# Direct tile-to-tile moves and a reordered hand-over between the spectral products and the first inverse transform

**Trace summary.** The page is one execution under the profiler, slowest core; times in us unless marked ns, Lnnn a source line. Parts: engine busy times, 40 slices in busy tenths (PEclk is TensorE's granted clock), DMA queues, the critical chain, the costliest instruction groups (busy, mean ns, idle before and its releaser), DMA issues.

```text
span 884.5 us, 19981 instructions
## 1 busy us (share of the span) xinstructions
PE 774.6 (88%) x7794; PEld 535.7 (61%) x7794; DVE 549.7 (62%) x1752; ACT 390.4 (44%) x586; POOL 428.7 (48%) x422
## 2 busy tenths in 40 slices
PE   0788999999998966667699999999999999999995
PEld 0577778887885845556355555655556565565552
DVE  5997898888502322222137777767777676777666
ACT  0454555545620100000026556565655655665664
POOL 0786778777810000000015556555655655655765
PEclk9977999989956988888699999999999999999999
DMA  9798998989799999999695587686776777675542
GB/s 347 274 326 295 315 296 281 297 291 312 251 323 418 378 417 420 408 416 406 222 262 176 195 293 233 225 286 214 261 252 227 239 265 244 230 267 198 202 168 119
DMA packets 126735, 248.76 MB, mean 281 GB/s; under 512 B 8370, under 2 KB 83762, under 8 KB 114610
## 3 DMA queue, kind: packets, MB, share of 16 engines
q1 hardware_dynamic: 122946, 242.48, 77.5%
q10 hardware_dynamic: 3696, 5.01, 1.6%
HBM read 176.03 MB, written 71.43 MB: 280 GB/s over the span
## 4 chain that ended last, share of the span: by engine, by line
PE 25%; POOL 25%; issue 17%; DVE 15%; DMA 15%; ACT 2%; SPq 0%; ACTq 0%; POOLq 0%; DVEq 0%
POOL arena L554 14%; DMA arena<-in_w_spec 11%; POOL l_r L546 10%; DVE ln_st L1133 6%; DVE gn_st L1086 6%; PE ps L619 5%; PE ps L603 4%; PE ps L699 3%; PE ps L585 3%; PE ps L796 2%; PE ps L805 1%; DMA arena<-in_x 1%; PE ps L667 1%; PE ps L831 1%; PE ps L854 1%
## 5 line engine op out<-in xcount | busy, mean ns | idle before, releaser
L546 POOL TENSOR_TENSOR l_r<-l_w,minus_half 128x8 f32<-128x8 f32 x64 | 105.4, 1647 | 373.8 <-DVE l_w L1125 373.8
L554 POOL TENSOR_TENSOR arena<-arena 128x1024 f32<-128x1024 f32 x63 | 149.5, 2373 | 3.2 <-ACT arena L1030 3.1
L1008 ACT ACTIVATE arena<-ps,gn_cur 128x1024 f32<-128x1024 f32 x64 | 71.3, 1115 | 145.6 <-PE ps L805 145.6
L1238 DVE TENSOR_TENSOR arena<-ps,arena 128x1024 f32<-128x1024 f32 x64 | 78.4, 1225 | 90.0 <-PE ps L854 89.7
L796 PE MATMUL ps<-arena,skip_s 128*128 128x512 f32 x256 | 121.2, 596 | 5.0 <-issue 3.8
L1133 DVE BATCH_NORM_STATS2 ln_st<-ps 128x6 f32<-128x128 f32 x512 | 108.0, 282 | 26.1 <-PE ps L585 26.1
L699 PE MATMUL ps<-arena,extra 128*16 128x128 f32 x2048 | 83.0, 322 | 39.4 <-DMA arena<-in_w_spec 36.0
L1253 DVE BATCH_NORM_STATS2 l_st<-ps 128x6 f32<-128x128 f32 x512 | 107.1, 283 | 0.0
L913 ACT ACTIVATE extra<-ps 128x512 f32<-128x512 f32 x128 | 76.3, 596 | 69.5 <-DVE ln_st L1133 68.8
L699 PEld LDWEIGHTS ps<-arena,extra 128*16 128x16 f32 x2048 | 69.2, 114 | 53.2 <-DMA arena<-in_w_spec 38.9
L585 PE MATMUL ps<-c_ident,arena 128*128 128x128 f32 x512 | 79.6, 306 | 22.4 <-POOL arena L493 22.0
(11 more groups left out here) (80 smaller groups left out, 1089.2 us busy)
## 6 DMA issues: line engine op xcount, KB each, us to landing
arena<-in_x SPq DMA_DIRECT2D x63, 1024.0 KB, 6.2
arena<-in_w_spec SPq DMA_DIRECT2D x11, 4224.0 KB
out_dram<-arena SPq DMA_DIRECT2D x63, 512.0 KB, 3.4
arena<-spec_x SPq DMA_DIRECT2D x32, 512.0 KB, 7.1
spec_x<-arena SPq DMA_DIRECT2D x126, 128.0 KB, 3.4
spec_x<-arena SPq DMA_DIRECT2D x62, 256.0 KB, 2.7
arena<-in_w_spec SPq DMA_DIRECT2D x15, 1024.0 KB, 22.0
arena<-spec_x SPq DMA_DIRECT2D x8, 1024.0 KB
```

What stands on the lines that cost most here:

```text
L546: nc.gpsimd.tensor_tensor(l2_r[i % 2][:, :], l2_w[i % 2][:, 3, :], minus_half[:, :], ALU.pow)\
L554: nc.gpsimd.tensor_tensor(ob[i % 2], r2[i % 2], xb[:, k * STEP:(k + 1) * STEP], ALU.add)\
L1238: nc.vector.tensor_tensor(rr[i % 2], banks(6 if last and n < B * STEPS - 1 else 2, 2), g[i % 4], ALU.add).then_inc(s_r, 1)
```

**Timings so far.**

| | before |
|---|---|
| median of 3 runs | 883.28 us |
| profiled execution, own time | 886.34 us |
| its span | 884.5 us |
| TensorE (PE) busy | 774.6 us, 88% |
| VectorE / GpSimd / ScalarE busy | 549.7 / 428.7 / 390.4 us |
| moved by the transfers | 248.76 MB, mean 281 GB/s |
| mean granted TensorE clock | 0.923 |

**Task.**

```python
def _sht(x):                       # forward spherical harmonic transform
    xf = rfft(x, axis=-1) * (2 * pi / NLON)
    return einsum('bckm,mlk->bclm', xf, PCT_FWD)

def _isht(f):                      # inverse
    xk = einsum('bclm,mlk->bckm', f, PCT)
    return irfft(xk, n=NLON, axis=-1, norm='forward')

def block(x):                      # x is group-normalised over 32 groups first
    xf = _sht(_ln_ch(x, ln1_g, ln1_b))
    w = w_spec_r + 1j * w_spec_i   # (128, 128, 32, 32)
    yf = einsum('bihw,oihw->bohw', xf[:, :, :32, :32], w)
    y = _isht(pad(yf)) + _conv1x1(x, skip_w, skip_b)
    y = gelu(y)
    z = _conv1x1(gelu(_conv1x1(_ln_ch(y, ln2_g, ln2_b), fc1_w, fc1_b)), fc2_w, fc2_b)
    return gelu(y + z)

out = x + block(group_norm(x))
```

**Modification.** For chunks 12 to 15 the first sample's terms go straight from the product tile to yt, 2 x 4 small transfers a chunk, without spec_y. Chunks 12 to 14 have product tiles of their own in space that x_spec has done with (`kept`), and their spec_y stores for the other samples are made later, together with chunk 15's, on ScalarE's queue. Chunks 12 to 14 are inverted inside chunk 15's product, ahead of its last weight piece, which is smaller. The spectrum is turned without chunk 15's lines, and these are then loaded into z_t by themselves. Step 1's skip products are made ahead, in banks 6 and 7, and the next sample's inverse slices move from steps 1 to 4 to steps 2 to 5 of the first sample. The first weight piece of chunk 3 is loaded earlier, and fewer warming matmuls are run.

```diff
+KEPT = SLOTS - 1
+LAST_PIECES = ((0, 8), (8, 20), (20, 28), (28, TERMS))
...
+        kept = spectra[:, 0:KEPT * 9 * C].rearrange("p (j k) -> p j k", j=KEPT)
...
+        def last_chunk_rows():
+
+            per = LAT // 2 // TURNS
+            return (z_t[CHUNKS - 1:128:CHUNKS, 0:per * C].rearrange("p (n o) -> p n o", o=C),
+                    scratch[0].rearrange("(n a j o) -> a n j o", a=8, j=CHUNKS, o=C)[:, 0:per, CHUNKS - 1, :])
+
+        def product_tile(j):
+
+            return kept[:, j - (CHUNKS - SLOTS), :] if CHUNKS - SLOTS <= j < CHUNKS - 1 else ys[j % 2]
+
+        def straight_rows(j, q, r):
+
+            t0, t1 = QUARTERS[q]
+            return (yt[64 * r + t0:64 * r + t1, j, :],
+                    product_tile(j)[32 * q + B * r:32 * q + B * r + 1, 0:(t1 - t0) * C])
+
+        def kept_rows(q):
+
+            t0, t1 = QUARTERS[q]
+            return (spec_y[:, CHUNKS - SLOTS:CHUNKS - 1, t0:t1, :].rearrange("p j t o -> p j (t o)"),
+                    kept[32 * q:32 * q + 16, :, 0:(t1 - t0) * C])
...
+            sp.wait_ge(s_leg, 2 * B - 3)
+            load_piece(3, 3, 0)
...
-            load_weights(3, 3)
+            for k in range(1, 4):
+                load_piece(3, 3, k)
...
-            for e in range(2):
-                sp.wait_ge(s_yo[e], 64 * (CHUNKS // 2 - e))
-            for r in range(2):
-                dst, src = product_rows(0, r, CHUNKS - SLOTS, CHUNKS - 1)
-                sp.dma_start(dst, src).then_inc(s_yt1, 16)
+            park_chunks(CHUNKS - SLOTS, CHUNKS - 1, s_zd3, 1, s_zo)
+            sp.wait_ge(s_zo, 32 * SLICES)
+            turn_spectrum(0, 0)
             sp.wait_ge(s_ya, CHUNKS)
             sp.wait_ge(s_yd, CHUNKS)
-            for q in (2, 3):
-                dst, src = chunk_rows(CHUNKS - 1, q)
-                sp.dma_start(dst, src).then_inc(s_yo[1], 16)
-            park_chunks(CHUNKS - SLOTS, CHUNKS - 1, s_zd3, 1, s_zo3)
-            sp.wait_ge(s_yo[1], 64 * CHUNKS // 2)
-            dst, src = product_rows(0, 0, CHUNKS - 1, CHUNKS)
-            sp.dma_start(dst, src).then_inc(s_yt, 16)
+            for q in range(4):
+                dst, src = straight_rows(CHUNKS - 1, q, 0)
+                sp.dma_start(dst, src).then_inc(s_straight[1], 16)
+            sp.wait_ge(s_zo3, 16)
+            turn_spectrum(1, 0)
             load_pixels(0, 1)
-            park_chunks(CHUNKS - 1, CHUNKS, s_zd, SLICES, s_zo)
-            sp.wait_ge(s_zo3, 32)
-            sp.wait_ge(s_zo, 32 * SLICES)
-            for k in range(TURNS):
-                turn_spectrum(k, 0)
-                if k == 0:
-                    load_products(1)
+            turn_spectrum(2, 0)
+            sp.wait_ge(s_rest, 128)
+            load_products(1)
             load_pixels(0, 2)
+            turn_spectrum(3, 0)
             load_pixels(0, 3)
...
             def product(j, e, slot, loaded, first, real=0):
...
-                    if last and blk in (0, 2, 4, 6):
-                        pe.wait_ge(s_wp[blk // 2], 16)
+                    for k, (t0, _) in enumerate(LAST_PIECES):
+                        if last and 4 * blk == t0:
+                            if k == len(LAST_PIECES) - 1:
+                                pe.wait_ge(s_zd, SLICES - 1)
+                                pe.wait_ge(s_straight[0], 128 * (SLOTS - 1))
+                                inverse_chunks(CHUNKS - SLOTS, CHUNKS - 1, 6).then_inc(s_il3, 1)
+                            pe.wait_ge(s_wp[k], 16)
...
             def sum_y(b, i, first):
...
+                at = 6 if first and i == 1 else 0
                 if first and i == 0:
                     pe.wait_ge(s_zd, 2)
-                else:
+                elif first and i == 2:
+                    pe.wait_ge(s_g1, 1)
+                elif not (first and i == 1):
                     pe.wait_ge(s_g1, b * STEPS + i)
...
                 if first and i == 0:
-                    stay_warm(2, 5)
+                    lats = xb[:, STEP:2 * STEP].rearrange("p (k e l) -> p e k l", e=2, l=LON)
+                    pe.wait_ge(s_zd3, 1)
+                    for e in range(2):
+                        nc.tensor.matmul(banks(6 + e, 1), skip_s[:, :], lats[:, e, :, :], start=True, stop=False)
+                    stay_warm(2, 1)
                 if i % 2 == 0:
                     pe.wait_ge(s_zx[i // 2], 16 * b + 16)
+                    if first and i == 0:
+                        pe.wait_ge(s_zn, 16)
...
-                    if not last and first <= i < SLICES + first:
-                        inverse_slice(b + 1, i - first, False)
+                    if not last and 2 * first <= i < SLICES + 2 * first:
+                        inverse_slice(b + 1, i - 2 * first, False)
...
             product(CHUNKS - 1, 1, SLOTS - 1, CHUNKS // SLOTS, False, MODES)
-            pe.wait_ge(s_zd, SLICES - 1)
-            pe.wait_ge(s_yt1, 32)
-            inverse_chunks(CHUNKS - SLOTS, CHUNKS - 1, 6).then_inc(s_il3, 1)
-            stay_warm(2, 5)
+            stay_warm(2, 3)
             pe.wait_ge(s_ya, CHUNKS)
             pe.wait_ge(s_yd, CHUNKS)
-            pe.wait_ge(s_yt, 32)
+            pe.wait_ge(s_straight[1], 128)
             inverse_chunks(CHUNKS - 1, CHUNKS, 4).then_inc(s_il, 1)
...
-                store_chunk(j, range(2 if j == CHUNKS - 1 else 4))
+                if j < CHUNKS - SLOTS:
+                    store_chunk(j)
+                else:
+                    act.wait_ge(s_ya, j + 1)
+                    act.wait_ge(s_yd, j + 1)
+                    for q in range(4):
+                        for r in range(j == CHUNKS - 1, 2):
+                            dst, src = straight_rows(j, q, r)
+                            nc.scalar.dma_start(dst, src).then_inc(s_straight[j == CHUNKS - 1], 16)
...
+            act.wait_ge(s_zx[0], 16)
+            act.wait_ge(s_zd, SLICES)
+            nc.scalar.dma_start(scratch[0].rearrange("(p r j o) -> p r j o", p=128, r=2, o=C)[:, :, CHUNKS - 1, :],
+                                z_lat.rearrange("p (r j) o -> p r j o", r=2)[:, :, CHUNKS - 1, :]).then_inc(s_zo3, 16)
+            act.wait_ge(s_zo3, 16)
+            dst, src = last_chunk_rows()
+            nc.scalar.dma_start(dst, src).then_inc(s_zn, 16)
+            for q in range(4):
+                dst, src = kept_rows(q)
+                nc.scalar.dma_start(dst, src).then_inc(s_rest, 16)
+                dst, src = chunk_rows(CHUNKS - 1, q)
+                nc.scalar.dma_start(dst, src).then_inc(s_rest, 16)
```

More of the change, by code:

```diff
@@ L63, in build @@
         extra = sb("extra", 2 * COMP * C // 2 + CHUNKS * TERMS)
-        x_spec = sb("x_spec", CHUNKS * 2 * B * TERMS).ap()\
-            .rearrange("p (j r s t) -> p j r s t", j=CHUNKS, r=2, s=B)
+        spectra = sb("x_spec", CHUNKS * 2 * B * TERMS)
+        x_spec = spectra.ap().rearrange("p (j r s t) -> p j r s t", j=CHUNKS, r=2, s=B)
+        kept = spectra[:, 0:KEPT * 9 * C].rearrange("p (j k) -> p j k", j=KEPT)
         wt = [arena[:, s * WEIGHTS:(s + 1) * WEIGHTS].rearrange("p (t r o) -> p t r o", t=TERMS, r=2)
@@ L203, in build @@
         s_wp = [sem(f"s_wp{k}") for k in range(4)]
+        s_straight = [sem(f"s_straight{k}") for k in range(2)]
+        s_rest = sem("s_rest")
         s_ya = sem("s_ya")
@@ L213, in build @@
         s_yt0 = sem("s_yt0")
-        s_yt1 = sem("s_yt1")
         s_yt2 = sem("s_yt2")
@@ L224, in build @@
         s_zx = [sem(f"s_zx{k}") for k in range(TURNS)]
+        s_zn = sem("s_zn")
         s_y = sem("s_y")
@@ L284, in wave_rows @@
                      s_fo[k // 2 % 2]) for r2 in range(2)]
+        def last_chunk_rows():
+            per = LAT // 2 // TURNS
+            return (z_t[CHUNKS - 1:128:CHUNKS, 0:per * C].rearrange("p (n o) -> p n o", o=C),
+                    scratch[0].rearrange("(n a j o) -> a n j o", a=8, j=CHUNKS, o=C)[:, 0:per, CHUNKS - 1, :])
         def product_rows(b, r, j0, j1):
             return yt[64 * r:64 * r + TERMS, j0:j1, :], spec_y[b + B * r, j0:j1, :, :].rearrange("j t o -> t j o")
+        def product_tile(j):
+            return kept[:, j - (CHUNKS - SLOTS), :] if CHUNKS - SLOTS <= j < CHUNKS - 1 else ys[j % 2]
         def chunk_rows(j, q):
             t0, t1 = QUARTERS[q]
-            return spec_y[:, j, t0:t1, :].rearrange("p t o -> p (t o)"), ys[j % 2][32 * q:32 * q + 16, 0:(t1 - t0) * C]
+            return spec_y[:, j, t0:t1, :].rearrange("p t o -> p (t o)"), product_tile(j)[32 * q:32 * q + 16, 0:(t1 - t0) * C]
+        def straight_rows(j, q, r):
[6 more added lines that the diff above has]
+                    kept[32 * q:32 * q + 16, :, 0:(t1 - t0) * C])
         block = ctx.enter_context(nc.Block())
@@ L391, in _ @@
             sp.dma_start(inv_p, inv_legendre).then_inc(s_ip, 16)
-            for k, (t0, t1) in enumerate(PIECES):
+            for k, (t0, t1) in enumerate(LAST_PIECES):
                 sp.dma_start(wt[SLOTS - 1][:, t0:t1, :, :], w_spec[CHUNKS - 1, :, t0:t1, :, :],
@@ L437, in sample @@
                     store_step(b, i)
```

(112 more changed lines are left out.)

**Estimate beforehand.** Transfers were taken to limit from 250 to 415 us, TensorE from 474 us, with a serial chain between. Gains of 2 + 8 + 1.9 less 3 made 9 us off 883.28: 874 us, range 866 to 882.

**Outcome.** Change in run time: +1.1%.

The changed kernel takes 894.19 us (median of 6 runs, 891.12 to 895.79) against 883.14 us (6 runs); the ratio is 1.011, 95% interval 1.0085 to 1.0136. It is slower, by about 9.7 us at that ratio (the medians themselves lie 11 us apart; the ratio is used throughout). The profiled executions have spans of 894.0 and 884.5 us.

What follows compares the result with a forecast made beforehand.

Steps and rivals of the forecast that it cites:

- The late terms: First sample's step 2: sample 1's terms, behind eight late stores, land near 447 us, wanted near 442; 3 us lost.
- the held product: Sign of a slower end: in-line wait for chunk 14's copies holds the last product; with late stores, about 889 us.
- a loss of over 1%: Outcome case for the whole kernel: slower by over 1%, chance 0.05.
- The bridge from the last product to the first inverse DFT: From 425.9 to 446.27 us: 20.3 us shrinks to about 12.2, a gain of 8 us.
- ScalarE's table load: It ran in a gap at 431.47 us and can come late too; no size given.
- Net 2 us gained ahead of the last product: Before the last product: less store traffic, earlier loading and fewer products, less 1 to 2 us of waiting; 2 us gained.
- The 2.0 us of store traffic: Ahead of the last weights, chunks 12 to 14 skip spec_y: 3 x 264 KB at 406 GB/s, about 2.0 us.
- the earlier weight piece: Piece 0 of chunk 3 may fill idle transfers near 260 us: another 0 to 2 us.
- Step 1's skip products made ahead: Behind the first inverse DFT, these products come off TensorE's busy start: about 1.9 us gained.

**Why the prediction was wrong.**

(Steps are counted from 0; the bridge is the way from the end of chunk 14's product to step 3's inverse DFT of the first sample; sample 1 is the second sample.)

The main cause: sample 1's terms arrive too late for step 2 of the first sample, because the spec_y stores of chunks 12 to 14, which used to run among the weights, were moved behind chunk 15's last lines, in front of that load. With these stores alone put back among the weights, and everything else of the change kept, the kernel took 887.04 us, a ratio of 1.0014 to the kernel before, where the whole change has 1.011 (894.19 us): 8.5 of the 9.7 us. In the trace the bridge fell from 57.18 to 48.07 us, and in it TensorE's wait for these terms from 9.28 to 3.77 us.

Point by point:

- **The late terms were forecast to cost 3 us; this is the step that failed worst.** They were put at 447 us with step 2 wanting them at 442. They landed at 461.3 us and were wanted at 452. From the issue of the first late store to the landing of the last went 14.1 us (440.85 to 454.96), because eight stores with 1.06 MB share the transfers with the pixels and the turned spectrum, and the load, 6.01 us, can start only behind them. The chain also started later than was forecast: the sum put the first inverse DFT at about 436 us (425.9 - 2 + 12.2), and it came at 444.66 us. The prediction named this chain, together with the held product, as the way to a slower kernel, at 889 us; that lay outside its range of 866 to 882 us, and a loss of over 1%, which is what came, had 5 in 100.

- **The clock behind the wait was left out; its term stood at nothing.** TensorE idled for 9.3 us, and the granted clock over the next 8.5 us was 0.54, that is near the lower level of 1.2 GHz; the work from sample 1's inverse to step 3's inverse DFT took 8.99 us. With ten warming matmuls in the wait, which itself stayed at 9.9 us, the clock was 1.00 (2.4 GHz), the same work took 5.28 us, and the ratio fell from 1.011 to 1.0063, about 4 us. With the stores back among the weights a wait of 3.77 us still stood, the granted clock behind it was 0.65 and the same work took 7.86 us; warming matmuls in that wait were not tried. The Trainium skill, "TensorE: Matmul & The Clock Gate", Part 1, describes this gate as throttled by default and released by activity; by that rule a wait costs more than its length, and the traces with and without the warming matmuls agree.

- **The bridge from the last product to the first inverse DFT was forecast to shrink from 20.3 to 12.2 us; it took 16.0** (428.6 to 444.66). The ten warming matmuls did leave the chain, and the first sample's terms did become small transfers. But chunk 15's direct copies took 7.0 us and not 4.5 (429.58 to 436.54; SyncE's half was issued only from 431.16 us, behind a turn of the spectrum), and the load of the last chunk's lines into place took 4.5 us and not 2.5 (440.14 to 444.66). The store was sized right (2.23 us for 2.1).

- **ScalarE's table load was named as possibly late and put at nothing; it was late.** It stood behind the eight stores' issues and began at 445.81 us, and TensorE waited 1.55 us for the GELU behind it. With four of the stores gone from there it began at 439.04 us, and the wait was 0.31 us.

- **Net 2 us gained ahead of the last product: it was lost there instead.** Chunk 15's product ends 15.4 us after chunk 14's, where it was 10.4. It was held by the direct copies of chunk 14, 5.95 us of idle TensorE; the step had allowed 1 to 2 us. Putting the inverse of chunks 12 to 14 behind the product brought chunk 15's inverse from 21.5 to 14.7 us after chunk 14's product where the load of sample 1's terms did not wait for the late stores, and from 21.8 to 16.9 where the stores were back among the weights, but the first inverse DFT moved by 1.4 to 2.3 us only, since the spectrum's turn then came last (waits of 4.56 and 5.53 us). So the direct copies and their place explain why the forecast gain did not come (an argument from the traces: the times of these runs do not separate), and hardly why the kernel became slower. The 2.0 us of store traffic and the earlier weight piece could not be seen: chunk 14's product ended 2.27 us earlier in the trace, but among the eight traces it ended between 408.2 and 415.5 us, most of that with no difference in the code ahead of it.

- **Step 1's skip products made ahead were forecast to take 1.9 us off: near.** From the first to step 2's inverse DFT it took 6.35 us against 9.02; the inverse slice of 1.06 us that moved out of there is part of it, and the 1.6 us left are put down to the skip products by subtraction only; no run changed them alone.

- **A small term was missed:** the inverse slices of sample 1 went from steps 1 to 4 to steps 2 to 5. In step 1 they had lain in the ramp; in step 5 one (1.06 us) stands in a step that TensorE fills. From step 3 to the end the seven traces of changed kernels take 423.4 to 424.1 us, against 422.69. That the slice is the reason is argued, not tested.

Run against run, the sum is this: the direct route and the skip products together left the first steps where they were (the first inverse DFT 31.40 us after chunk 14's product, against 30.74), and the late stores, with the cold clock behind the wait that they cause, made 8.5 of the 9.7 us that the kernel lost. What stays open: with the stores back among the weights the ratio is 1.0014 and with the inverse behind the product as well 0.9993, both with intervals that hold 1, so whether the rest of the change helps at all is not settled. What the landing of the small copies waits for is not shown either, only that a second queue does not bring it earlier.

**What to carry to other kernels.**

Before a transfer is moved "to later, where nobody waits", follow what reads it: a store that is one of several ahead of a load is on the path of the load's first reader, and moving it from a stage that streams anyway (where its 0.79 MB at 406 GB/s would take about 2 us, an estimate) to a serial bridge can cost more than the rest of the change saves: here 8.5 us. A wait put in line in TensorE's program is paid by everything behind it, so place it where its data have already landed by the trace, and price it with the cold clock that follows, not with its length alone.

When a chain has several branches that join (here the last chunk and the turn of the spectrum), shortening one gains only up to the next: in one pair of runs the last chunk's inverse came 6.8 us earlier and the join 2.3 us.

**What the runs showed of the hardware.**

- Small copies from tile to tile are not quick among other traffic: eight of 4 to 4.5 KB took 7.02 us to issue on ScalarE's queue and landed 5.03 us after the last issue, while weights were streaming at about 400 GB/s. Split over SyncE's and ScalarE's queues they were in place no sooner (11.3 against 11.2 us after the product). The Trainium skill, "DMA: Bandwidth & Descriptors", section "Issuing engines are not separate DMA queues", states that transfers of all issuing engines run on the same 16 DMA engines and that a second issuer saves only time on the sequencer. The traces agree: ScalarE's issue time for one chunk's copies fell from 5.55 us (eight) to 3.17 us (four), and the landing came no sooner.

- The time to issue a transfer depends on what is under way: the two loads of sample 1's terms took 0.79 us to issue behind the last store's landing, in the changed kernel and with the stores of chunks 12 to 14 back among the weights, and 9.19 and 9.37 us in the two runs that issued them among the late stores, though they were a quarter smaller there. What held them is not shown.

- The granted clock fell with TensorE's idle time: 0.54 over the 8.5 us behind a wait of 9.28 us, 0.65 over the 7.8 us behind one of 3.77 us, and 1.00 where matmuls filled the wait.
